# Graph stage of a relational layer: node features multiplied by the four weights before the mask products instead of after them

## The edit

Per graph, x is only centred (`xc`, no division by the deviation), turned by TensorE (`xT`), and each node tile of it is multiplied at once by all four weights (512 columns, float32). The product is scaled by the node's inverse deviation and by one common unit (from the largest absolute weight), split into a high part (ScalarE) and a low part (VectorE), and kept as float16 `xw`. The masks are now the stationary operand, 128x128 each, and the high and the low part of `xw` (128 columns each) move; all 64 products of a chunk accumulate in `y_ps`. `times_weights` and `copy_h` are gone. The identity is a load of its own, and it and the weights are issued from ScalarE's queue at the start; `add_x` multiplies y by the unit. VectorE's, ScalarE's and TensorE's orders of work in the graph stage are rewritten, and the warm-up matmuls go from 12 to 5.

The core of the diff:

```diff
-    WARM_UP = 12
+    WARM_UP = 5
...
-        xn = sb("xn", [P, B, T, D])
-        x_hi = sb("x_hi", [P, B, T, D], F16)
-        x_lo = sb("x_lo", [P, B, T, D], F16)
-        hT = sb("hT", [P, C, R, OWN])
+        xc = sb("xc", [P, B, T, D])
+        xT = sb("xT", [P, B, T, D])
+        xw = sb("xw", [P, B, T, R, 2, D], F16)
...
-        hT_ps = [psum[:, C + r, 0:OWN] for r in range(R)]
+        xT_ps = [psum[:, C - 1 - half, 0:HT * D].rearrange("p (j d) -> p j d", d=D) for half in range(HALVES)]
+        xw_ps = [psum[:, C + i, :].rearrange("p (r d) -> p r d", d=D) for i in range(T)]
+        most_ps = psum[:, 1, 0:P]
...
-            sp.dma_start(wg[:, :, :], gnn_weight).then_inc(s_wg, 16)
...
+            def turn_x(b, half):
+
+                pe.wait_ge(s_xc, b * HALVES + half + 1)
+                if b == 0 and half == 0:
+                    pe.wait_ge(s_ident, 16)
+                if b > 0:
+                    pe.wait_ge(s_xT, (b - 1) * HALVES + half + 1)
+                for i in range(half * HT, (half + 1) * HT):
+                    last = nc.tensor.transpose(xT_ps[half][:, i - half * HT, :], xc[:, b, i, :], ident[:, :])
+                last.then_inc(s_xT_ps, 1)
+
+            def turn_w_most():
+
+                pe.wait_ge(s_w_most, 1)
+                nc.tensor.matmul(most_ps, w_most.broadcast_to([P, P]), ident[:, :], start=True, stop=True)\
+                    .then_inc(s_most_ps, 1)
+
+            def weigh_x(b, i):
+
+                pe.wait_ge(s_xT, b * HALVES + i // HT + 1)
+                if b == 0 and i == 0:
+                    pe.wait_ge(s_wg, 16)
+                if b > 0:
+
+                    pe.wait_ge(s_lo, (b - 1) * T + i + 1)
+                nc.tensor.matmul(xw_ps[i], xT[:, b, i, :], wg[:, :, :], start=True, stop=True).then_inc(s_xw, 1)
+
+            def sum_masks(c, half):
 
                 b = c // CPB
-                for half in halves:
-                    if half == 0 and c >= 1:
-
-                        pe.wait_ge(s_hT[c - 1], r + 1)
-                    if half == 0 and c == CPB and r == R - 1:
-
-                        pe.wait_ge(s_bias, 1)
-                        pe.wait_ge(s_prep_dve, 2)
-                    if c < CPB:
-                        pe.wait_ge(s_masks[c], half * R + r + 1)
-                    elif half == 0:
-                        pe.wait_ge(s_masks[c], r + 1)
-                    for part_of_x, written in ((x_hi, s_hi), (x_lo, s_lo)):
-                        pe.wait_ge(written, b * HALVES + half + 1)
-                        for i in range(half * HT, (half + 1) * HT):
-                            last = nc.tensor.matmul(hT_ps[r], part_of_x[:, b, i, :], masks[:, c, r, i, :],
-                                                    start=(i == 0 and part_of_x is x_hi),
-                                                    stop=(i == T - 1 and part_of_x is x_lo))
+                if c == C - 1 and half == 0:
+
+                    pe.wait_ge(s_bias, 1)
+                    pe.wait_ge(s_prep_dve, 2)
+                for t in range(TPC):
+                    for i in range(half * HT, (half + 1) * HT):
+                        if t == 0:
+                            pe.wait_ge(s_lo, b * T + i + 1)
+                        for r in range(R):
+                            if c < CPB and t == 0 and i == half * HT:
+                                pe.wait_ge(s_masks[c], half * R + r + 1)
+                            if c >= CPB and t == 0 and i == 0:
+                                pe.wait_ge(s_masks[c], r + 1)
+                            one = masks[:, c, r, i, t * P:(t + 1) * P]
+                            first = half == 0 and t == 0 and i == 0 and r == 0
+                            final = half == HALVES - 1 and t == TPC - 1 and i == T - 1 and r == R - 1
+                            nc.tensor.matmul(y_ps[c][:, t, :], one, xw[:, b, i, r, 0, :], start=first, stop=False)
+                            last = nc.tensor.matmul(y_ps[c][:, t, :], one, xw[:, b, i, r, 1, :],
+                                                    start=False, stop=final)
                 if half == HALVES - 1:
-                    last.then_inc(s_h_sum[c], 1)
-
-            def times_weights(c, r):
-
-                pe.wait_ge(s_hT[c], r + 1)
-                for t in range(TPC):
-                    last = nc.tensor.matmul(y_ps[c][:, t, :], hT[:, c, r, t * P:(t + 1) * P], wg[:, r, :],
-                                            start=(r == 0 and t == 0), stop=(r == R - 1 and t == TPC - 1))
-                if r == R - 1:
                     last.then_inc(s_y, 1)
...
+            turn_x(0, 0)
+            turn_w_most()
+            weigh_x(0, 0)
+            turn_x(0, 1)
+            for i in range(1, T):
+                weigh_x(0, i)
+            sum_masks(0, 0)
+            sum_masks(0, 1)
+            sum_masks(1, 0)
+            turn_x(1, 0)
+            turn_x(1, 1)
+            sum_masks(1, 1)
+            for i in range(T):
+                weigh_x(1, i)
             prepare_w2()
-            for r in range(R):
-                sum_masks(2, r, range(HALVES))
-            for r in range(R):
-                times_weights(1, r)
-            sum_masks(3, 0, range(HALVES))
-            for r in range(R):
-                times_weights(2, r)
-            for r in range(1, R):
-                sum_masks(3, r, range(HALVES))
-            for r in range(R):
-                times_weights(3, r)
+            for c in range(CPB, C):
+                for half in range(HALVES):
+                    sum_masks(c, half)
             run_scan("pe", {"turn": step_turn, "product": step_product, "bias": step_bias})
...
+            act.dma_start(ident[:, :], identity).then_inc(s_ident, 16)
+            act.dma_start(wg[:, :, :], gnn_weight).then_inc(s_wg, 16)
...
+            def copy_xT(b, half):
 
                 own = slice(half * HT, (half + 1) * HT)
-                act.wait_ge(s_xn, half + 1)
-                nc.scalar.activation(x_hi[:, 0, own], xn[:, 0, own], ACT.Identity,
-                                     scale=SPLIT_SCALE).then_inc(s_hi, 1)
-
-            def copy_h(c, r):
-
-                act.wait_ge(s_h_sum[c], r + 1)
-                nc.scalar.activation(hT[:, c, r, :], hT_ps[r], ACT.Identity,
-                                     scale=1.0 / SPLIT_SCALE).then_inc(s_hT[c], 1)
+                act.wait_ge(s_xT_ps, b * HALVES + half + 1)
+                nc.scalar.activation(xT[:, b, own], xT_ps[half], ACT.Identity).then_inc(s_xT, 1)
+
+            def high_part(b, i):
+
+                act.wait_ge(s_xw, b * T + i + 1)
+                act.wait_ge(s_rstd_per_unit, b * HALVES + i // HT + 1)
+                nc.scalar.activation(xw[:, b, i, :, 0, :], xw_ps[i], ACT.Identity,
+                                     scale=rstd_per_unit[:, b, i:i + 1]).then_inc(s_hi, 1)
...
-            high_part(0)
+            copy_xT(0, 0)
             convert(0, 0)
+            copy_xT(0, 1)
+            high_part(0, 0)
+            high_part(0, 1)
             convert(0, 1)
-            high_part(1)
+            high_part(0, 2)
+            high_part(0, 3)
             convert(1, 0)
             convert(1, 1)
-            for r in range(R):
-                copy_h(0, r)
+            copy_xT(1, 0)
+            copy_xT(1, 1)
             convert(2, 0)
-            copy_h(1, 0)
             convert(2, 1)
-            copy_h(1, 1)
-            copy_h(1, 2)
+            for i in range(T):
+                high_part(1, i)
             convert(3, 0)
-            copy_h(1, 3)
             convert(3, 1)
-            for r in range(R):
-                copy_h(2, r)
             step_tanh(0, 0)
             step_silu(0, 0)
-            copy_h(3, 0)
             step_tanh(1, 0)
-            copy_h(3, 1)
             step_silu(1, 0)
-            copy_h(3, 2)
             step_tanh(2, 0)
-            copy_h(3, 3)
             step_silu(2, 0)
...
-            def normalise_x(b, half):
-
+            def centre_x(b, half):
+
+                own = slice(half * HT, (half + 1) * HT)
+                nc.vector.tensor_tensor(xc[:, b, own], x1[:, b, own], over_features(st1[:, b, own, 1]), ALU.subtract)\
+                    .then_inc(s_xc, 1)
+
+            def most_of_w():
+
+                dve.wait_ge(s_wg, 16)
+                nc.vector.tensor_reduce(w_most[:, :], wg[:, :, :], AXIS.XY, ALU.max, apply_absolute_value=True)\
+                    .then_inc(s_w_most, 1)
+
+            def choose_unit():
+
+                dve.wait_ge(s_most_ps, 1)
+                nc.vector.tensor_reduce(all_most[:, :], most_ps, AXIS.X, ALU.max).then_inc(s_all_most, 1)
+                dve.wait_ge(s_all_most, 1)
+                nc.vector.tensor_scalar(unit[:, :], all_most[:, :], 1e-30, 1.0 / PRODUCT_RANGE, ALU.max, ALU.mult)\
+                    .then_inc(s_unit, 1)
+                dve.wait_ge(s_unit, 1)
+                nc.vector.reciprocal(per_unit[:, :], unit[:, :]).then_inc(s_per_unit, 1)
+
+            def scaled_rstd(b, half):
+
```

(151 more changed lines are left out.)

3 lines of the change are left out of this document (removed).

## The computation

```python
x = x + gnn(_layernorm(x), adj, weight, bias)      # x (16, 512, 128), weight (4, 128, 128)
x = x + ffn(_layernorm(x), ln_w, ln_b, W, b)

def gnn(x, relation, weight, bias):                # relation (16, 512, 512), values 0..4
    masks = (relation[None] == [1, 2, 3, 4]).astype(x.dtype)
    h = einsum('rbnm,bmd->rbnd', masks, x)
    y = einsum('rbnd,rdo->bno', h, weight)
    return y + bias

def ffn(x, ln_w, ln_b, W, b):                      # 30 times:
    h = h + 0.01 * tanh(h)
    h = h * sigmoid(h)
    h = layernorm(h) * ln_w + ln_b
    h = einsum('bsc,dc->bsd', h, W) + b
```

## The kernel as it stood

| what | value |
|---|---|
| time, median of 3 runs (lowest to highest) | 163.43 us (162.83 to 163.76) |
| the profiled execution: its own time, its span | 163.36 us, 161.5 us (slowest core) |
| busy in the span: PE, DVE, ACT, POOL | 139.4 (86%), 145.6 (90%), 138.6 (86%), 103.1 (64%) us |
| DVE busy in 5:10, 10:15, 15:20, 20:25, 25:30, 30:35 us | 3.94, 4.86, 4.76, 4.63, 3.71, 3.45 of 5 us |
| PE busy in the same stretches | 3.94, 5.00, 5.00, 5.00, 5.00, 3.03 of 5 us |
| granted TensorE clock, 25:30, 30:35, 35:40, 40:45 us | 1.00, 0.89, 0.77, 1.00 |
| DVE mask compare of 128x512 (L530) and 128x1024 (L537), mean | 290 ns, 413 ns |
| DVE bn_stats of 128x256 (L492); small scale of 128x2 (L497) | 429 ns; 169 ns |
| POOL power of 128x2 (L268) | 715 ns |
| PE sum of chunk 2 (17.37 to 20.97), its times_weights (23.63 to 25.43) | 3.60 us, 1.80 us |

### One profiled run, no edit

The page is one execution under the profiler, slowest core; times in us unless marked ns, Lnnn a source line. Parts: engine busy times, 40 slices in busy tenths (PEclk is TensorE's granted clock), DMA queues, the critical chain, the costliest instruction groups (busy, mean ns, idle before and its releaser), DMA issues.

```text
span 161.5 us, 3454 instructions; the slowest of 8 cores (159.7 to 161.5 us)
## 1 busy us (share of the span) xinstructions
PE 139.4 (86%) x1108; PEld 111.9 (69%) x1108; DVE 145.6 (90%) x505; ACT 138.6 (86%) x448; POOL 103.1 (64%) x193
## 2 busy tenths in 40 slices
PE   6799999869888888888888888888888998888881
PEld 2289899767666667777677766666667777776760
DVE  1699998677999999999999999999999999999993
ACT  3287343478999999999999999999999999999980
POOL 0303105625777777778777777777777778877771
PEclk9999999968999999999999999999999999999998
DMA  2994000000000000000000000000000000000003
GB/s 64 236 293 175 2 0 0 4 2 0 0 0 4 2 2 0 4 0 2 0 0 4 0 2 0 4 0 2 0 4 0 0 0 2 4 2 0 2 4 130
DMA packets 2709, 3.84 MB, mean 24 GB/s; under 512 B 385, under 2 KB 1538, under 8 KB 2690
## 3 DMA queue, kind: packets, MB, share of 16 engines
q1 hardware_dynamic: 2688, 3.61, 7.7%
q10 hardware_dynamic: 2, 0.00, 0.0%
HBM read 3.08 MB, written 0.52 MB: 22 GB/s over the span
## 4 chain that ended last, share of the span: by engine, by line
ACT 74%; PE 13%; DVE 4%; DMA 3%; POOL 2%; issue 1%; SPq 0%; POOLq 0%; DVEq 0%
ACT v L445 24%; ACT tanh_out L434 23%; ACT vT L450 19%; ACT psum L439 8%; PE psum L322 7%; PE psum L332 3%; DMA adj_in<-adj_t 3%; PE psum L357 1%; POOL rstd L268 1%; POOL rstd L281 1%; DVE u L632 1%; DVE h L561 1%; PE psum L347 1%; DVE stats L492 1%; DVE psum L645 1%
## 5 line engine op out<-in xcount | busy, mean ns | idle before, releaser
L281 POOL TENSOR_TENSOR rstd<-var,minus_half 128x2 f32<-128x2 f32 x120 | 84.0, 700 | 13.0 <-DVE var L651 5.6
L357 PE MATMUL psum<-w,vT 128*128 128x128 f32 x480 | 64.7, 278 | 0.4 <-ACT vT L450 0.3
L357 PEld LDWEIGHTS psum<-w,vT 128*128 128x128 f32 x480 | 59.9, 195 | 0.9 <-ACT vT L450 0.8
L632 DVE SCALAR_TENSOR_TENSOR u<-tanh_out,psum 128x256 f32<-128x256 f32 x116 | 47.8, 412 | 4.6 <-ACT tanh_out L434 0.7
L492 DVE BATCH_NORM_STATS2 stats<-v 128x6 f32<-128x256 f32 x120 | 50.7, 423 | 0.5 <-ACT v L445 0.5
L445 ACT ACTIVATE v<-u 128x256 f32<-128x256 f32 x120 | 49.5, 412 | 1.7 <-DVE u L632 1.7
L450 ACT ACTIVATE vT<-psum 128x256 f32<-128x256 f32 x120 | 44.8, 374 | 1.3 <-PE psum L347 1.2
L434 ACT ACTIVATE tanh_out<-psum 128x256 f32<-128x256 f32 x116 | 44.4, 382 | 0.3 <-PE psum L370 0.3
L645 DVE TENSOR_TENSOR psum<-psum,rstd 128x128 f32<-128x128 f32 x120 | 42.5, 355 | 0.5 <-POOL rstd L281 0.3
L347 PE MATMUL psum<-consts,u 128*128 128x128 f32 x240 | 42.7, 280 | 0.0
L373 PE MATMUL psum<-bias,ones 128*128 128x256 bf16 x60 | 17.2, 287 | 14.0 <-DVE psum L645 14.0
(11 more groups left out here) (47 smaller groups left out, 84.0 us busy)
## 6 DMA issues: line engine op xcount, KB each, us to landing
adj_in<-adj_t SPq DMA_DIRECT2D x8, 256.0 KB, 7.0
x<-x SPq DMA_DIRECT2D x4, 128.0 KB, 4.9
out<-x SPq DMA_DIRECT2D x4, 128.0 KB, 1.9
wg<-gnn_weight SPq DMA_DIRECT2D x1, 256.0 KB, 7.1
consts<-columns SPq DMA_DIRECT2D x1, 193.0 KB, 7.4
bias<-part SPq DMA_DIRECT2D x3, 0.2 KB, 1.7
ffn_bias<-rows ACTq DMA_DIRECT2D x1, 0.5 KB
```

What stands on the lines that cost most here:

```text
L281: nc.gpsimd.tensor_tensor(rstd[:, c], var[:, c], minus_half[:, 0:TPC], ALU.pow)\
L357: last = nc.tensor.matmul(h_ps[c][:, t, :], vT[:, c, t, :], w2[:, :], start=(own_banks or t == 0), stop=(own_banks or t == TPC - 1))
L632: nc.vector.scalar_tensor_tensor(out=u[:, c], in0=tanh_out[:, c], scalar=TANH_SHARE, in1=h0[:, c] if step == 0 else h_ps[c], op0=ALU.mult, ...
```

## A guess before measuring

VectorE was taken as the bound: 6.7 us work plus about 1 us waits put chunk 3's masks at about 30 us; 5.8 and 3.85 us later, tanh at about 39.7, 7.2 us later: 170.6 us, range 167.4 to 174.0.

## Measured

The edit cost 6.4% of the run time.

The changed kernel takes 173.93 us (median of 10 runs) against 163.34 us before (median of 10 runs): 10.6 us more, a ratio of 1.0642 with a 95% interval of 1.061 to 1.0674. It is slower, as forecast, and just inside the upper edge of the range (174.0 us). The ratio is taken from fast runs alone and leaves out one run of the changed kernel, 179.69 us, in which the four cores of one die had a granted clock of 0.815 to 0.848.

The account below looks back on a forecast made before the run.

Parts of the forecast that it names:

- whatever shifts tanh of chunk 3 shifts the end: Scan start: its order begins in earnest with this tanh at 32.47 us; the 30 steps behind it are untouched.
- nearly even: TensorE before the scan: eight products of 512 columns replace four times_weights; a chunk's sum takes some 4.2 us instead of 3.6.
- TensorE sets the pace of the rest: Kernel before: VectorE is done with the masks of chunk 3 at 22.27 us; TensorE sets the pace after that.
- the prediction's way to be faster: VectorE's added work falls into waits, TensorE stays the gate, two times_weights save 3.6 us, giving 160 us; chance of faster 0.06.
- VectorE pays: VectorE, from first x to the masks of chunk 3: already busy without a gap, it gets 6.7 us more work.
- plus about 1 us of waits: VectorE ahead of the masks of chunk 3: about 1 us of waits for weights and the later relation matrices.
- The stretch behind the masks: From the masks of chunk 3: 5.8 us to u of chunk 2, then 3.85 us to tanh of chunk 3.
- The worse case: TensorE at half clock after new waits in the weighing of graph 1, holding the low parts back 3 us more.

## Looking back

### Why the prediction was right in its direction and low in its size

The prediction was 170.6 us, 7.2 us more than before, with a range of 167.4 to 174.0; it came to 173.93, 10.6 us more. The mechanism held, VectorE's way to tanh of chunk 3, and one term of it, the waits, was too small by 3.7 us; that the time still lay inside the range, by 0.1 us, is partly luck.

**The main cause.** The scan's 30 steps hang on tanh of chunk 3, and that came 9.3 us later on the mean of the cores (41.64 against 32.35 us; 10.35 us on the slowest), against 10.6 us in the kernel's time. Two things delay it in about equal parts. First, no mask sum can start before the weights are loaded and x has been centred, turned, copied, multiplied and split: the first one starts at 12.66 us instead of 7.14, 5.5 us later. The masks of chunk 2 hang on that, as ScalarE converts their matrix only after a copy that waits for TensorE's sums (3.86 us). Second, VectorE needs 12.1 us instead of 6.5 from the masks of chunk 2 to those of chunk 3: four low parts of 128x512 (2.6 us), the bias, add_x and normalisation of chunk 1 moved ahead (2.2 us) and a wait for GpSimd (0.58 us). Of the 11.1 us of both, 1.9 are given back elsewhere. Runs stand behind most of it. With the low parts left out tanh 3 came 2.2 us earlier, with chunk 1's work back in its old place 1.5 us, with 12 warm-up products instead of 5 the first sum and tanh 3 both came 1.7 us earlier. With these three, a constant unit and an earlier conversion of chunk 2's matrix together, 6.2 of the 10.5 us came back; the 4.2 us left were not taken apart by a run. And 4.8 us of idle VectorE work put into the kernel before, ahead of the masks of chunk 3, made it 5.1 us slower, 3.5 us on the core whose granted clock did not fall.

**The step "whatever shifts tanh of chunk 3 shifts the end".** Right to within 1 us. From that tanh to the end the slowest core took 129.0 us before and 129.6 after, and in all the variants of the changed kernel the cores took 128.7 to 129.7 us. The means of the cores are 128.4 and 129.4 us, and the prediction had nothing for this last 1.0 us, which goes with the clock (below).

**The step on TensorE, "nearly even".** Right in its conclusion. The sum of a chunk was forecast at 4.2 us from two starts 0.07 us apart (64 times 0.07 us is 4.5); it measured 0.056 us a product, 3.6 us for 64, as long as the 32 wide ones that it replaces. The Trainium skill, on the page TensorE: Matmul & The Clock Gate, in the section Back-to-back issue gap, has two figures for products of 128 columns: about 56 ns isolated and about 81 ns in a stream with a weight load each. This trace agrees with the first, 0.056 us, and not with the second, although each product loads its own 128x128 masks. TensorE has 3 us of slack at the end: its last mask sum ends at about 37 us and VectorE's add_x of chunk 3 starts at 40.24.

**"TensorE sets the pace of the rest".** The chain that ended last in the kernel before runs over TensorE up to 25.43 us:

```profile
17.37 3.60 PE psum L322 x32
20.97 1.79 PE psum L332 x16
22.76 0.87 PE psum L322 x8
23.63 1.80 PE psum L332 x16
25.53 0.44 DVE x L551
```

That much was right, but VectorE had next to no room beside it, as the idle work showed. Both engines were at their limit. So the prediction's way to be faster, VectorE's added work falling into waits while TensorE stays the gate, did not open: in the kernel after, the gate was VectorE from the masks of chunk 2 on, and ahead of them the chain that begins with the load of the weights.

**The step "VectorE pays", 6.7 us of work.** The amount was right: 6.7 us by the timelines of the two kernels. Where it acts was not. VectorE was said to be busy without a gap from the first x on, where it had 1.6 us of waits in 18.5 us, and all of the new work was laid on the path, but the four low parts of graph 0, 2.8 us, fall into time that VectorE spends waiting: without all eight low parts (5.7 us of work) the kernel won only some 1.7 us, and tanh of chunk 3 came 2.2 us earlier. Where a low part cost nothing, leaving it out only made the next wait longer.

**The step "plus about 1 us of waits". This is the one that failed.** VectorE waits 6.3 us ahead of the masks of chunk 3 instead of 1.6, so 4.7 us came on and not 1: 2.45 us for the weights, which landed at 7.03 us on the slowest core, 1.8 us for ScalarE's high parts, 1.48 us for ScalarE's conversion of chunk 2, and 0.58 us for GpSimd. I had counted what the new work costs each engine and not how long the new chain is. Before, a mask sum needed masks and x. Now it needs weights, a reduction, a column product, turned x, a copy, a product, a high part and a low part, on three engines in turn, with every engine's order fixed. The cut of the warm-ups from 12 to 5, which the prediction did not mention, made that chain slower: its first products ran at half pace, 0.85 us a record against 0.44 later, and putting it back was worth 1.9 us in the kernel's time.

**The stretch behind the masks.** The prediction gave 5.8 us to u of chunk 2 and 3.85 us on to tanh of chunk 3, 9.65 us; on the slowest core it was 9.3 us. The sum of all steps is then 22.27 + 6.7 + 1 + 9.65 = 39.6 us (39.7 in the prediction), and with the measured 6.7 and 4.7 us of work and waits, 0.2 us off for the earlier start and 9.3 behind it, 42.8 us, the mark of the trace.

**The worse case,** TensorE at its half clock in the products of graph 1, did not happen. They ran at 0.44 us a record, and on the slowest core the granted clock reads 1.00 up to 40 us. It was the products of graph 0 that ran at half pace at first, behind the wait for the weights. Windows of the kernel after (length; busy PE, PEld, DVE, ACT, POOL; granted clock; DMA share, GB/s):

```profile
25.00:30.00 5.00, 3.21 (x45) 2.45 (x43) 4.35 (x11) 2.03 (x4) 1.25 (x2) 1.00 0.00 0
...
35.00:40.00 5.00, 2.47 (x41) 2.23 (x38) 2.76 (x10) 1.39 (x4) 2.29 (x4) 1.00 0.00 0
40.00:45.00 5.00, 2.42 (x16) 2.12 (x17) 3.45 (x11) 2.28 (x8) 1.61 (x3) 0.78 0.01 2
45.00:50.00 5.00, 5.00 (x28) 4.92 (x28) 3.77 (x13) 3.69 (x13) 2.48 (x5) 0.54 0.01 3
```

The clock falls where TensorE has been half idle from 35 to 45 us, at the start of the scan. The kernel before has such a dip on only four of its cores (2, 3, 4 and 7; on core 4 to 0.89 and 0.77 at 30 to 40 us); the other four read 1.00 from 20 to 55 us. Those four took 127.7 to 128.0 us from tanh of chunk 3 to the end, the four with the dip 128.7 to 129.0. In the kernel after all eight have it, and took 128.8 to 129.7. So the dip goes with the 1.0 us by which this stretch is longer on the mean of the cores (129.4 against 128.4); no run changed the clock alone.

### What to carry to other kernels

Add up an engine's new work, but also walk the first result through the new chain of engines and loads, wait by wait: here the amount of work was forecast within 0.1 us, the waits at 1 us instead of 4.7. Work added to an engine that runs in program order costs only where the engine has no wait left ahead of the gate; the same low part was free in one half of the stage and cost nearly its full time in the other. And where all that follows a mark is rigid, compare the mark on all cores: the first mask sum of the changed kernel started between 11.19 and 13.85 us, and tanh of chunk 3 kept that spread (40.16 to 42.82). Two things made it, the landing of the weights (4.77 to 7.03 us) and the pace of the first products (2.86 to 4.21 us for six).

### What the runs showed of the hardware that I had not expected

- In the changed kernel TensorE's early products start 0.85 us apart a record (8.36 us) and the later ones of the same shape 0.44 us (21.44 us), while the granted clock reads 1.00 in both stretches. Ahead of those at half pace TensorE had been idle for 2.45 us, and between its five warm-ups, which ended at 3.65 us, and 7.77 us it had 0.69 us of work; with twelve, the first product took 0.96 us to the next instruction instead of 1.70. The six records behind them took 2.86 to 4.21 us on the eight cores, with twelve warm-ups 2.74 us on all of them. In this early stretch the pace of the records says more than the column of the clock.
- In the kernel without low parts a clearing of 128x2048 float16 by GpSimd (8.47 to 10.27 us) held up VectorE: a scale of 128x2 lasted from 8.70 to 10.29 us, 1.59 us instead of 0.23, and four mask compares 2.18 us instead of 0.89. The Trainium skill says on the page SBUF — State Buffer, section Who interferes with whom, that VectorE's tensor_scalar can take the port pair that it shares with GpSimd, and that whoever comes second is blocked until the other is done. The trace agrees: the scale ends 0.02 us after the clearing. In the kernel with all five edits at once a scale that started at 4.03 us lasted 0.42 us instead of 0.17 and ended 0.03 us after two clearings (0.88 to 4.42 us), while the statistics of 128x256 that started at 3.56 us took their usual 0.43 us.
- The weights, one load of 256 KB issued at 1.16 us, were first read between 4.77 and 7.03 us on the eight cores of one execution of the changed kernel.
